# Layer 0's transposed input and four kinds of row: from TensorE transposes to loads and an HBM scratch

**Trace summary.** One profiled execution on the slowest core, in us unless ns is written; L12 is line 12 of the kernel. 1 busy time (PEld: TensorE's weight loads), 2 busy tenths in 40 slices (PEclk: granted clock), 3 DMA queues, 4 the chain that ended last, 5 costly groups with the idle time before them and its releaser, 6 DMA issues. The chain is left out here.

```text
span 620.9 us, 12973 instructions
## 1 busy us (share of the span) xinstructions
PE 588.0 (95%) x4200; PEld 556.1 (90%) x4200; DVE 510.7 (82%) x1907; ACT 430.0 (69%) x1253; POOL 332.3 (54%) x424
## 2 busy tenths in 40 slices
PE   5989999999999999999999999999999999999754
PEld 4979999999999999999999999999999999988643
DVE  3478988898898888988988989889888898898841
ACT  2467767777777777777777777777777777777442
POOL 2554655665556656655566566555565665343222
PEclk9999999999999999999999999999999999999976
DMA  7211112110121211101111111011221110011100
GB/s 229 86 44 43 44 43 61 60 51 30 42 61 61 61 61 60 51 29 44 60 61 61 61 60 50 28 45 60 61 61 61 59 35 25 20 35 44 34 18 34
DMA packets 24767, 33.10 MB, mean 53 GB/s; under 512 B 2806, under 2 KB 15484, under 8 KB 24700
## 3 DMA queue, kind: packets, MB, share of 16 engines
q1 hardware_dynamic: 24700, 32.27, 16.7%
HBM read 23.87 MB, written 8.39 MB: 52 GB/s over the span
## 5 line engine op out<-in xcount | busy, mean ns | idle before, releaser
L73 PE MATMUL psum<-w_hi,h_hi 128*128 128x258 f32 (+2 forms) x512 | 165.6, 339 | 4.6 <-DVE w_lo L1012 2.5
L73 PE MATMUL psum<-w_lo,h_hi 128*128 128x258 f32 (+2 forms) x512 | 158.8, 328 | 0.0
L73 PE MATMUL psum<-w_hi,h_lo 128*128 128x258 f32 (+2 forms) x512 | 107.9, 335 | 0.0
L73 PEld LDWEIGHTS psum<-w_hi,h_hi 128*128 128x128 f32 x512 | 97.9, 191 | 11.1 <-DVE w_lo L1012 2.7
L73 PEld LDWEIGHTS psum<-w_lo,h_hi 128*128 128x128 f32 x512 | 98.2, 192 | 5.5
L424 POOL TENSOR_TENSOR rstd<-vareps,minus_half 128x2 f32<-128x2 f32 x32 | 22.1, 692 | 104.5 <-DVE vareps L1117 99.5
L73 PEld LDWEIGHTS psum<-w_hi,h_lo 128*128 128x128 f32 x512 | 75.7, 191 | 1.3
L479 POOL TENSOR_TENSOR y<-scaled,x 128x512 f32<-128x512 f32 x32 | 40.9, 1279 | 60.7 <-ACT scaled L658 60.7
L465 POOL TENSOR_TENSOR xb<-x,value_bias 128x512 f32<-128x512 f32 x32 | 41.0, 1281 | 46.8 <-DVE x L1185 41.8
L1258 DVE CUSTOM_DVE_ANT_0 alpha<-exp,adj 128x128 f32<-128x128 f32 x64 | 39.3, 648 | 22.6 <-ACT exp L664 22.6
L554 ACT ACTIVATE hop_upper<-psum 128x512 fp32r<-128x512 f32 x32 | 19.2, 599 | 43.3 <-PE psum L732 43.3
(11 more groups left out here) (158 smaller groups left out, 1899.9 us busy)
## 6 DMA issues: line engine op xcount, KB each, us to landing
x<-x_in SPq DMA_DIRECT2D x32, 256.0 KB, 3.5
adjT<-adjT_in SPq DMA_DIRECT2D x64, 128.0 KB, 2.2
y_out<-y SPq DMA_DIRECT2D x32, 256.0 KB, 2.4
adj<-adj_in SPq DMA_DIRECT2D x32, 128.0 KB, 2.1
w_all<-weights_in SPq DMA_DIRECT2D x1, 770.0 KB, 7.6
w_all<-weights_in SPq DMA_DIRECT2D x1, 640.0 KB, 7.2
w_setup<-setup_in SPq DMA_DIRECT2D x1, 517.0 KB, 5.6
w_setup<-setup_in SPq DMA_DIRECT2D x1, 514.0 KB, 4.5
```

Of the source, the lines that this page charges most:

```text
L73: last = pe.matmul(out, a, b, start=(start and n == 0), stop=(stop and n == len(steps) - 1))
```

**Old kernel.**

| engine | busy us | share of the span | instructions |
|---|---|---|---|
| TensorE (PE) | 588.0 | 95% | 4200 |
| TensorE weight load (PEld) | 556.1 | 90% | 4200 |
| VectorE (DVE) | 510.7 | 82% | 1907 |
| ScalarE (ACT) | 430.0 | 69% | 1253 |
| GpSimd (POOL) | 332.3 | 54% | 424 |

**Reference program.**

```python
h = relu(layernorm(x)); x = x + L0(h, adj, ...)   # likewise L1, L2, L3

# L0: bilinear attention with adjacency
weight = adj * exp(query @ keyt.T);  weight /= weight.sum(2);  return weight @ value
# L1: additive attention, then three hops
e = leaky_relu(sj[:, None, :] + si[:, :, None] + ab)
t = adj * exp(e);  t /= t.sum(-1) + 1e-12
H = Xk @ Wk[0] + bk[0] + (t@Xk) @ Wk[1] + bk[1] + (t@t@Xk) @ Wk[2] + bk[2];  return relu(H)
# L2: masked additive attention, softmax over axis 1
e = leaky_relu(Wh1 + Wh2.T);  att = softmax(where(adj > 0.5, e, -9e15), 1);  return elu(att @ Wh)
# L3: one weight per node
w = softmax(sum((q @ k.T / 8) * adj, -1), 1);  return w * v
```

**Modification.** The steps of the pipeline are written out as one function per operation and pair; a list gives each engine's order for the first pairs, for a steady loop (`STEADY_FROM, STEADY_TO = 10, 28`) and for the last pairs. The orders within a step are new, and so is the placement of tiles in PSUM. From pair 2 on, layer 0 loads a second copy of its input with features on the partitions; the negated mean and the inverse deviation of each node go to an HBM scratch and come back as rows on all partitions. The rows of layers 1, 2 and 3 go the same way in all pairs but the last two. Layer 3's softmax runs on all partitions, with a second exponential on the column, and `w3col` with its transpose is gone. VectorE's masked product `alpha` is an ordinary instruction with a sum, with the epsilon added by an instruction of its own.

```diff
+ROWS_BY_PE = 30
+TURNS_BY_DMA = 2
...
+            def do_load_xT(p):
+                last = sync.dma_start(xT0[:, s], xT_in[p])
...
+            def do_m0_put(p):
+                sync.wait_ge(s_rstd0, p + 1)
+                sync.wait_ge(s_negmean0, p + 1)
+                last = sync.dma_start(m0_scratch[s].rearrange("(n j v) -> n j v", j=G, v=2), norm_parts0[:, s])
...
+            def do_m0_get(p):
+                sync.wait_ge(s_m0_put[s], landed(p - 2))
+                last = sync.dma_start(m0_rows[:, s], m0_scratch[s].partition_broadcast(P))
...
+            def do_sj_put(p):
+                sync.wait_ge(s_hop2_cols, p + 1)
+                last = sync.dma_start(sj_scratch[s].rearrange("(n j) -> n j", j=G), hop2_cols[:, s, 1])
...
+            def do_sj_get(p):
+                sync.wait_ge(s_sj_put[s], landed(p))
+                last = sync.dma_start(sj_rows[:, s], sj_scratch[s].partition_broadcast(P))
...
+            for k in range(STEADY_FROM, STEADY_TO):
+                do_load_x(k)
+                do_m0_put(k - 1)
+                do_wh1_put(k - 6)
+                do_load_adjT0(k - 3)
+                do_load_adjT2(k - 6)
+                do_w3_put(k - 8)
+                do_m0_get(k - 1)
+                do_wh1_get(k - 6)
+                do_w3_get(k - 8)
+                do_sj_put(k - 4)
+                do_sj_get(k - 4)
+                do_load_adj1(k - 3)
+                do_store(k - 9)
+                do_load_xT(k - 1)
...
+            def do_centred0(p):
+                pool.wait_ge(s_m0_get[s], landed(p - 2))
+                pool.wait_ge(s_load_xT[s], landed(p - 2))
+                last = pool.tensor_tensor(xT0[:, s], xT0[:, s], row0(s, 0), ALU.add)
...
+            def do_normed0T(p):
+                last = pool.tensor_tensor(normed0T[:, s], xT0[:, s], row0(s, 1), ALU.mult)
...
+            def do_leaky1(p, free=None, count=0):
+                if p < 30:
+                    act.wait_ge(s_sj_get[s], landed(p))
+                row = row_by_graph(sjrow, sj_rows, p, s)
...
-                        last = vec.tensor_tensor_reduce(alpha[:, s, j], exp1[:, s, j], adj1[:, s, j], 1.0, ROWSUM_EPS, ALU.mult, ALU.add,
-                                                        accum_out=rowsum1[:, s, j:j + 1])
+                    last = vec.scalar_tensor_tensor(alpha[:, s, j], exp1[:, s, j], 1.0, adj1[:, s, j], ALU.mult, ALU.mult,
+                                                    accum_out=rowsum1[:, s, j:j + 1])
...
-                    last = pe.transpose(w3col, soft3[:, s], ident[0:G, 0:G])
...
+                last = vec.tensor_tensor(w3col_sb[:, s], expcol3[:, s], suminv3[:, s], ALU.mult)
```

More of the change, by code:

```diff
@@ L28, with landed @@
 S_COLS = 1031
[L31 to L62, removed]
+def landed(p):
+    return 16 * (p // 2) + 16
 def accumulate(pe, out, terms, start=False, stop=False):
@@ L241, in graph_layers_kernel @@
         s_hop2_rest = sem("hop2_rest")
+        s_sj_put = [sem(f"sj_put_{i}") for i in range(2)]
+        s_sj_get = [sem(f"sj_get_{i}") for i in range(2)]
         s_sjrow = sem("sjrow")
@@ L262, in graph_layers_kernel @@
         s_dots2 = sem("dots2")
+        s_wh1_put = [sem(f"wh1_put_{i}") for i in range(2)]
+        s_wh1_get = [sem(f"wh1_get_{i}") for i in range(2)]
         s_wh1row = sem("wh1row")
@@ L290, in graph_layers_kernel @@
         s_w3 = sem("w3")
+        s_w3_put = [sem(f"w3_put_{i}") for i in range(2)]
+        s_w3_get = [sem(f"w3_get_{i}") for i in range(2)]
         s_w3row = sem("w3row")
@@ new lines, in _ @@
+            do_rstd0(8)
+            do_xb(7)
+            do_normed0T(7)
+            do_rstd2(3)
+            do_rstd1(5)
+            do_norm1_1(5)
+            do_out(0)
+            do_norm1_0(5)
+            do_rstd0(9)
+            do_att0(6)
+            do_rstd3(2)
+            do_norm3_1(2)
+            do_norm3_0(2)
+            do_xb(8)
+            do_rstd2(4)
+            do_out(1)
+            for k in range(STEADY_FROM, STEADY_TO):
+                do_rstd1(k - 4)
+                do_norm1_1(k - 4)
+                do_norm1_0(k - 4)
+                do_centred0(k - 2)
+                do_normed0T(k - 2)
+                do_att0(k - 3)
+                do_rstd3(k - 7)
+                do_norm3_0(k - 7)
+                do_norm3_1(k - 7)
+                do_rstd0(k)
+                do_rstd2(k - 5)
+                do_xb(k - 1)
+                do_out(k - 8)
@@ new lines, in do_h0, with do_keyq_out @@
+            def do_h0(p):
+                s = p % 2
+                act.wait_ge(s_lo0, p + 1)
+                last = act.activation(h0[:, s], turned0(p, s), ACT.Relu)
+                last.then_inc(s_h0, 1)
+            def do_keyq_out(p):
+                s = p % 2
+                if p == 0:
+                    act.wait_ge(s_vectors, 1)
+                act.wait_ge(s_keyq_lo, p + 1)
+                for m in range(C):
+                    last = act.activation(keyq_sb[:, s, m, :], keyq[:, m, :], ACT.Identity, bias=vectors[:, m:m + 1])
+                last.then_inc(s_keyq_out, 1)
@@ new lines, in do_leaky1 @@
+            def do_leaky1(p, free=None, count=0):
+                s = p % 2
+                if p < 30:
+                    act.wait_ge(s_sj_get[s], landed(p))
+                if p >= 30:
+                    act.wait_ge(s_sjrow, p - 29)
+                if free is not None:
+                    act.wait_ge(free, count)
+                row = row_by_graph(sjrow, sj_rows, p, s)
+                for j in range(G):
+                    last = act.activation(leaky1[:, s, j], row[:, j], ACT.Prelu, bias=hop2_cols[:, s, 0, j:j + 1], alpha=SLOPE)
+                last.then_inc(s_leaky1, 1)
@@ new lines, in do_exp1, with do_trans @@
+            def do_exp1(p):
+                s = p % 2
+                act.wait_ge(s_leaky1, p + 1)
+                last = act.activation(exp1[:, s], leaky1[:, s], ACT.Exp)
+                last.then_inc(s_exp1, 1)
+            def do_trans(p):
+                s = p % 2
+                act.wait_ge(s_rowinv1, p + 1)
+                for j in range(G):
+                    last = act.activation(trans[:, s, j], alpha[:, s, j], ACT.Identity, scale=rowinv1[:, s, j:j + 1])
+                last.then_inc(s_trans, 1)
@@ new lines, in do_leaky2, with do_exp2 @@
+            def do_leaky2(p):
+                s = p % 2
+                act.wait_ge(s_z2, p + 1)
+                last = act.activation(leaky2[:, s], z2[:, s], ACT.Prelu, alpha=SLOPE)
+                last.then_inc(s_leaky2, 1)
+            def do_exp2(p):
+                s = p % 2
+                act.wait_ge(s_max2, p + 1)
+                for j in range(G):
+                    last = act.activation(exp2[:, s, j], leaky2[:, s, j], ACT.Exp, bias=negmax2[:, s, j:j + 1],
+                                          accum_out=sum2[:, s, j:j + 1])
+                last.then_inc(s_exp2, 1)
@@ new lines, in do_att2, with do_mixh_up @@
+            def do_att2(p):
+                s = p % 2
+                act.wait_ge(s_suminv2, p + 1)
+                for j in range(G):
+                    last = act.activation(att2[:, s, j], exp2[:, s, j], ACT.Identity, scale=suminv2[:, s, j:j + 1])
+                last.then_inc(s_att2, 1)
+            def do_mixh_up(p):
+                s = p % 2
+                act.wait_ge(s_mixh, p + 1)
+                last = act.activation(mixh_hi[:, s], mixh, ACT.Copy)
+                last.then_inc(s_mixh_up, 1)
@@ new lines, in do_vqk_out, with do_exp3 @@
+            def do_vqk_out(p):
+                s = p % 2
+                act.wait_ge(s_vqk_lo, p + 1)
+                last = act.activation(vqk_sb[:, s], vqk[:, :, 0:D + QK], ACT.Copy)
+                last.then_inc(s_vqk_out, 1)
+            def do_exp3(p):
+                s = p % 2
+                act.wait_ge(s_max3, p + 1)
+                row = row_by_graph(w3row, w3_rows, p, s)
+                for j in range(G):
+                    last = act.activation(exp3[:, s, j], row[:, j], ACT.Exp, bias=negmax3[:, s, j:j + 1], accum_out=sum3[:, s, j:j + 1])
+                last.then_inc(s_exp3, 1)
@@ new lines, in _ @@
+            do_att2(3)
+            do_hop2_up(5)
+            do_scaled3(1)
+            do_keyq_out(7)
+            do_mixh_up(3)
+            do_h2(4)
+            for k in range(STEADY_FROM, STEADY_TO):
+                do_vqk_out(k - 8)
+                do_leaky1(k - 5, s_keyq_out, k - 2)
+                do_negmean1(k - 4)
+                do_exp1(k - 5)
+                do_elu_exp(k - 7)
+                do_kbias(k - 3)
+                do_exp0(k - 3)
+                do_trans(k - 5)
+                do_transT_up(k - 5)
+                do_hi1(k - 4)
+                do_val0_out(k - 3)
+                do_negmean3(k - 7)
+                do_hop1_up(k - 5)
+                do_hi0(k - 2, s_lo1, k - 3)
+                do_leaky2(k - 6)
+                do_exp3(k - 8)
+                do_hop2_cols(k - 4)
+                do_exp2(k - 6)
+                do_negmean0(k)
```

(227 more changed lines are left out.)

2908 lines of the change are left out of this document (2168 added, 740 removed).

**Estimate beforehand.** The prediction took TensorE to bound the kernel at about 18.0 us per pair. From 622.4 us it took 34 us for removed transposes and 6 us for filling and draining, giving 582 us, range 564 to 600.

**Effect.** Run time went up by 29.9%.

The changed kernel takes 809.63 us (median of 4 runs, 804.51 to 817.8) against 621.75 us: a ratio of 1.299, 95% interval 1.289 to 1.309. The forecast was 582 us. The ratio leaves out the slowest of the four runs, 817.8 us, which was in a slower state (clock 0.892, against 0.896 to 0.908 in the others) and is the profiled execution, with a span of 816.0 us.

What follows compares the result with a forecast made beforehand.

Steps and rivals of the forecast that it cites:

- the trip is 4 to 5 us: Rows' write and broadcast read through HBM: each lands about as a 128 KB load does, 2.1 us, together 4 to 5 us.
- puts several microseconds of other work between: New order of work: several microseconds of other work stand between a row's producer and its consumer.
- The forecast of which engine is the limit: Steady pairs: TensorE sets the pair's 18.0 us, so its saving lies on the path; VectorE stays below TensorE's 16.8 us.
- The slower outcome: Row trips queue on the in-order DMA issuer, stall VectorE and ScalarE over 2 us per pair; about 635 us, chance 0.06.
- the sum: Whole kernel: 622.4 us less 34 us for transposes and 6 us for filling and draining gives 582 us.
- The saving on TensorE: Ten transposes per pair leave TensorE from the third pair on: 1.1 to 1.2 us per pair, 34 us over 30 pairs.
- near 15 us per pair: VectorE's work, about 15.8 us per pair before, ends near 15 us as an ordinary product replaces the 648 ns one.
- The filling and draining stretches: Start and end of the run, ordered anew: credited with a gain of 6 us.

**Why the prediction was wrong.**

- **The main cause.** The change replaces a TensorE transpose by a write to HBM and a broadcast read, and engines that execute in order stand still until that trip has landed. The clearest proof is one such trip alone, for layer 2's row, in the otherwise unchanged kernel: 786.39 us instead of 621.76 us. VectorE waited for that row 32 times, 121.1 us in all, and a pair went from 17.75 to 22.5 us. In the whole change, letting layers 1 to 3 read the rows of the pair before, with every trip still made, brought the time from 809.63 to 713.78 us.

- **The step that failed: "the trip is 4 to 5 us", and the order "puts several microseconds of other work between".** It priced write and read like a 128 KB load of the quiet kernel, 2.1 us each. By the medians of the changed kernel's trace the writes take 3.0, 4.0 and 5.3 us and the reads 4.1 to 4.5 us, so a trip takes 7.3 to 9.4 us; in one steady step layer 3's trip took 6.38 + 4.02 us. The work set between producer and reader is less: in that same step layer 2's row came 10.7 us after its products, and VectorE was through with what stood between after 7.8 us. With layer 2's trip alone, in the order of the kernel before, the trip took 9.2 us and VectorE had 5.0 us of work in it. Both numbers had to be compared for each row; the prediction compared neither with the order's rows. The Trainium skill, "DMA: Bandwidth & Descriptors", section "Anatomy of one DMA — SWDGE (gpsimd) path", gives a DMA of that path a fixed cost of about 2.0 us, most of it the receipt of the write, and adds that an HBM target can delay it. The DMAs here are issued by SyncE and not on that path, and no run here shows how much of a write is its receipt. What the traces show is that a 1 KB write to HBM is not cheaper than a 128 KB load, and that it takes 3 to 5 us; the measurement decides.

- **The forecast of which engine is the limit.** It held TensorE's work for the length of a pair. With the change the length is a ring across engines: write and read of layer 3's row 10.4 us, VectorE, TensorE, ScalarE and VectorE again, 23.8 us, in which TensorE is one part. An unrelated VectorE instruction behind the waiting one, `hop_rest`, was what kept TensorE from going on (68.0 us in 26 waits). In the window from 40 to 780 us TensorE is busy for 596.29 of 740 us and stands for the rest. Its granted clock, 1.00 in the kernel before, averages 0.89 over that window, so some of it ran at the lower of its two levels (1.2 instead of 2.4 GHz), and TensorE's own work became longer: between 200 and 430 us it is busy for about 19.2 us of a pair of 23.1 us (191.19 of 230 us, clock 0.88), against 16.9 us of a pair of 17.16 us for the same matmuls without any trip (226.90 of 230 us, clock 1.00). By this estimate 2.3 of the 5.9 us between these two pairs are TensorE's longer work; how much of it lies on the ring was not measured. With the rows of the pair before, and so with most of the waits for rows gone, the clock in that stretch was 0.99.

- **The slower outcome was named but underpriced.** The prediction's way to slower, row trips that land late and stall VectorE and ScalarE in every pair, is what happened. VectorE stood for the rows of layers 2 and 3 for 90.5 us and ScalarE for layer 1's for 20.4 us, some 3.0 and 0.7 us per pair (30 pairs), so the stall itself is near the "over 2 us" that it named; but a pair became 5.3 us longer, the time is 809.63 us where it gave 635 us, and it had a chance of 0.06. Its detail, trips that queue at the in-order issuer, was tested only where the rows of layers 1 to 3 were no longer waited for: there, with the issuer freed from waiting for writes, the time went from 713.78 only to 700.68 us. What the issuer adds while the rows are waited for was not measured by itself.

- **Traffic was left out of the sum.** With the rows no longer waited for, leaving the trips of layers 1 to 3 out altogether from the third pair on brought a further 45 us, 700.68 to 655.83 us. Not all of that is shown to be traffic: VectorE's masked product fell from 37.9 to 22.2 us in all between these two runs, with fewer of them beside a pass of GpSimd (see below). The packets rise from 24,767 to 63,648 and the DMA engines' queue share from 16.7% to 36.8%; an adjacency load lands after 2.2 us before, 5.4 us in the changed kernel, and 2.9 us with these trips left out. Loads that used to be early then hold engines themselves: when one adjacency load was issued behind layer 3's small write and the broadcast reads instead of ahead of them, GpSimd's wait for it rose from 13.9 to 74.3 us and the time did not fall (814.28 us).

- **The saving on TensorE was real, but a little smaller.** The prediction took 1.1 to 1.2 us per pair. With no trip in any pair, stores are 17.16 us apart (219.86 to 391.41 us, ten pairs), with TensorE busy for 226.90 of 230 us between 200 and 430 us, that is 16.9 us of a pair: about 0.8 us less than 17.75 us, of which 0.6 us reach the time.

- **VectorE did not get lighter.** The prediction saw it near 15 us per pair. The masked product fell from 648 to 404 ns, twice per pair; but the sum's epsilon became a tiny instruction of its own that takes 664 ns, and the tiny `nbias` went from 152 to 690 ns, against which layer 0's `vareps` fell from 631 to 212 ns. VectorE's busy time rose from 510.7 to 548.8 us, 16.0 to 17.2 us per pair. The traces show beside what such instructions take long (start us, length us; two lines of GpSimd, POOL, and three of VectorE, DVE; the first three from the kernel before):

```profile
311.42 1.28 POOL L479 TENSOR_TENSOR y<-scaled,x 128x512 f32<-128x512 f32 x1 [1.61 <-ACT scaled L658]
311.72 1.12 DVE L1258 CUSTOM_DVE_ANT_0 alpha<-exp,adj 128x128 f32<-128x128 f32 x1 [0.84 <-ACT exp L664]
312.77 0.28 DVE L1258 CUSTOM_DVE_ANT_0 alpha<-exp,adj 128x128 f32<-128x128 f32 x1
...
411.68 1.58 POOL L650 TENSOR_TENSOR xT<-xT,m_rows 128x512 f32<-128x512 f32 x1
412.38 0.90 DVE L2356 TENSOR_SCALAR rowsum1e<-rowsum 128x2 f32<-128x2 f32 x1
```

  The long instances end about when GpSimd's pass ends. In the kernel before, the 36 masked products that overlap no such pass take 0.28 to 0.29 us, the 28 that do take 1.06 to 1.14 us: the 648 ns that the prediction took for the price of the old instruction is a mean of the two, and the ordinary instruction, 0.25 to 0.47 us for the 60 of 64 that overlap a pass by less than 0.4 us, is no faster than the old one was without overlap. In the changed kernel `nbias` takes 0.85 to 1.49 us where it overlaps a pass by more than that (22 of 32) and 0.14 to 0.16 us elsewhere, the epsilon's instruction 0.89 to 1.35 us (19 of 32) and 0.15 to 0.41 us. So the new order moved this cost from some instructions to others. No run moved GpSimd's passes alone.

- **The filling and draining stretches gained nothing.** Credited with 6 us, they lost. Even with none of the trips the kernel takes 636.36 us: its first store comes at 114.2 us instead of 100.4 us, and what the steady pairs gain is spent again before the last store. In the first 115 us TensorE waits there 7.2 us for one split of the weights on VectorE; in the kernel before its longest wait for such a split is 2.5 us. Whether the reordered loads, the transposed load or the order of the first pairs make these 14 us was not separated.

- **The sum as measured.** Waits for the rows of layers 1 to 3, with what they cost in clock: 96 us. The DMA issuer's stopping until a write has landed: 13 us. The rest of these three trips' effect from the third pair on: 45 us, in which the longer landing times and VectorE's slower products were not separated. Layer 0's trip and the first pairs' trips: 19 us. New order, filling and draining, with no trip at all: 15 us. These are the steps from 809.63 over 713.78, 700.68, 655.83 and 636.36 to 621.76 us in this order of removal; in another order the shares would differ, as the 165 us for one trip alone show.

**What to carry to other kernels.**

Before a transpose is replaced by a trip through memory, set the trip's length, as a write and a read under the new traffic, against the work that the order has between producer and reader on the reading engine; if it is less, the difference is paid in every step, and by every engine that depends on what stands behind the wait. A reader that sits a whole step later takes the wait away (96 of 188 us here, tried with the rows of another pair), but not the traffic: with rows two pairs old the kernel still took 700.68 us. Here leaving the transposes was faster than every form of the trip that was tried. A mean duration is the price of an instruction only if it takes the same time wherever it stands; its shortest and longest tell. A busy share of 95% tells which engine sets the pace only as long as no new latency enters its ring.

**What was unexpected.**

A write of 1 KB, 8 bytes from each partition, took no less time to land than a load of 128 KB: 4.1 us by median in the old order with one trip, twice the 2.1 us of such loads of `adj`. In that run a wait of 3.8 us per pair on average went with a pair longer by 4.8 us (22.5 against 17.75 us), although VectorE was busy for only 264 of 300 us in the kernel before; TensorE's lower clock, 0.92 instead of 1.00, may have a share in it. And with the three kinds of row two pairs old, so that in the middle of the run none of them is waited for, a pair still took 18.8 us, against 17.15 us without their trips.
